# The first three batches' order of work in a two-layer conditioned transformer

**Profile.** One profiled execution on the slowest core, in us unless ns is written; L12 is line 12 of the kernel. 1 busy time (PEld: TensorE's weight loads), 2 busy tenths in 40 slices (PEclk: granted clock), 3 DMA queues, 4 the chain that ended last, 5 costly groups with the idle time before them and its releaser, 6 DMA issues.

```text
span 176.5 us, 5028 instructions
## 1 busy us (share of the span) xinstructions
PE 159.5 (90%) x1823; PEld 129.2 (73%) x1823; DVE 114.3 (65%) x307; ACT 117.6 (67%) x237; POOL 95.0 (54%) x259
## 2 busy tenths in 40 slices
PE   7998988999898999879897989999999999888993
PEld 6575876777786767668675878878787767677893
DVE  6669478896796765345165987977977775433222
ACT  3346578898798866673566656978899667664220
POOL 8469578668542758644777353566454425440000
PEclk9999999999999999999999999999999999999999
DMA  5939513134233200045000002330330000000111
GB/s 138 302 126 241 210 25 100 59 104 90 84 100 107 97 4 2 4 126 189 0 0 0 6 0 61 119 96 14 100 102 4 0 4 0 4 0 19 34 35 51
DMA packets 10134, 12.15 MB, mean 69 GB/s; under 512 B 878, under 2 KB 9718, under 8 KB 10110
## 3 DMA queue, kind: packets, MB, share of 16 engines
q1 hardware_dynamic: 9790, 11.76, 22.5%
q10 hardware_dynamic: 320, 0.07, 0.2%
HBM read 11.01 MB, written 0.81 MB: 67 GB/s over the span
## 4 chain that ended last, share of the span: by engine, by line
PE 60%; DVE 17%; POOL 8%; issue 7%; ACT 6%; POOLq 0%; DVEq 0%; ACTq 0%
DVE nm L721 9%; PE S L1045 8%; PE S L931 8%; PE bank L999 8%; PE bank L1063 8%; PE bank L1028 4%; PE bank L878 4%; PE bank L899 3%; ACT Pr L506 3%; PE S L872 3%; PE bank L983 3%; PE bank L889 3%; PE bank L911 2%; PE bank L1014 2%; POOL rstd L377 2%
## 5 line engine op out<-in xcount | busy, mean ns | idle before, releaser
L721 DVE TENSOR_REDUCE nm<-S 128x8 f32<-128x1024 f32 x32 | 38.8, 1218 | 2.8 <-PE S L922 2.3
L506 ACT ACTIVATE Pr<-S 128x1024 f32<-128x1024 f32 x32 | 32.8, 1026 | 3.5 <-PE S L931 3.2
L393 POOL TENSOR_TENSOR HS<-hf,HS 128x128 fp32r<-128x128 f32 x29 | 13.3, 459 | 35.2 <-ACT HS L464 35.1
L931 PE MATMUL S<-Q2T,KT 32*128 32x128 f32 x256 | 21.1, 282 | 4.1 <-DVE nm L721 3.0
L931 PEld LDWEIGHTS S<-Q2T,KT 32*128 32x128 f32 x256 | 16.9, 185 | 10.3 <-ACT Pr L506 7.0
L1063 PE MATMUL bank<-w,GE 128*128 128x144 f32 (+1 forms) x160 | 22.7, 289 | 1.0 <-DVE HS L686 0.9
L1045 PE MATMUL S<-HTM,w 128*128 128x512 f32 x80 | 23.0, 413 | 0.1
L1063 PEld LDWEIGHTS bank<-w,GE 128*128 128x128 f32 (+1 forms) x160 | 21.1, 190 | 2.2 <-ACT GE L536 1.4
L922 PE MATMUL S<-KT,Q1T 27*128 27x128 f32 x256 | 19.8, 283 | 0.5 <-DVE KT L715 0.5
L999 PE MATMUL bank<-Pr,V 128*32 128x128 f32 x512 | 18.3, 277 | 1.2 <-ACT Pr L506 1.0
L377 POOL TENSOR_TENSOR rstd<-veps,mhalf 128x1 f32<-128x1 f32 x32 | 17.8, 556 | 2.7
(11 more groups left out here) (103 smaller groups left out, 330.6 us busy)
## 6 DMA issues: line engine op xcount, KB each, us to landing
MOD<-ada_scratch SPq DMA_DIRECT2D x12, 432.0 KB, 3.7
MOD<-ada_scratch SPq DMA_DIRECT2D x2, 864.0 KB, 6.9
wada<-in_w_ada SPq DMA_DIRECT2D x4, 216.0 KB, 4.4
raw<-in_w_fc SPq DMA_DIRECT2D x2, 288.0 KB
w<-in_w_fc SPq DMA_DIRECT2D x2, 288.0 KB
out_x<-X SPq DMA_DIRECT2D x8, 72.0 KB, 1.6
raw_q<-in_w_qkv SPq DMA_DIRECT2D x2, 216.0 KB
X<-in_x SPq DMA_DIRECT2D x1, 360.0 KB, 5.4
```

The source lines that it names most:

```text
L393: nc.gpsimd.tensor_tensor(hs[:, LO_A:LO_A + P], h[:, 0:P], hs[:, 0:P].bitcast(F32), ALU.subtract)
L506: nc.scalar.activation(Pr[:, half * HALF:(half + 1) * HALF], S2[:], ACT.Exp, scale=SCALE).then_inc(exp_done[half], 1)
L721: nc.vector.tensor_reduce(nm[:, n % 2, half * H // 2:(half + 1) * H // 2], s1_bank(b, half)[:].rearrange("p (h t) -> p h t", t=T), AX.X, A ...
L931: last = nc.tensor.matmul(S2[:, k * BANK + g * T:k * BANK + (g + 1) * T], KT[r, n % 3, c], Q2T[r, c], start=True, stop=True)
```

**Timings so far.**

- time, median of 3 runs: 178.86 us (178.30 to 179.44)
- profiled execution: its time, its span: 178.4 us, 176.5 us
- busy: PE, PE weight load: 159.5 us (90%), 129.2 us (73%)
- busy: ACT, DVE, POOL: 117.6 us (67%), 114.3 us (65%), 95.0 us (54%)
- chain that ended last: PE 60%, DVE 17%, POOL 8%, issue 7%, ACT 6%
- mean granted TensorE clock: 0.998

**Computes.**

```python
# two layers like this one, B, T, C = 8, 128, 144; H = 16 heads of D = 9; F = 576
def layer(x, c, ...):
    ada = silu(c) @ W_ada + b_ada                        # (8, 864)
    shift_a, scale_a, gate_a, shift_m, scale_m, gate_m = split(ada, 6)
    h = layernorm(x) * (1 + scale_a) + shift_a
    q, k, v = split(h @ W_qkv + b_qkv, 3)                # 16 heads each
    attn = softmax(q @ k.T / sqrt(9))                    # 128 x 128 per head
    x = x + gate_a * ((attn @ v) @ W_proj + b_proj)
    h = layernorm(x) * (1 + scale_m) + shift_m
    x = x + gate_m * (gelu(h @ W_1 + b_1) @ W_2 + b_2)   # 144 -> 576 -> 144
    return x
```

**Patch.** Only the prologue is rearranged; every later slot keeps its code. The load of the second and third batch of x goes ahead of the second half of W_ada. The second batch's statistics begin before the first batch's low part, and its low part moves from GpSimd to VectorE. Its transposes write to another PSUM bank (ht_bank) and stand, with its qkv, before the first scores on TensorE; the first layer's ada columns stand behind the first transposes instead of ahead of them. The low part of its QK stands between the two first row maxima, and its K is copied out by ScalarE instead of VectorE. The initialisation of o moves from VectorE to GpSimd. There are eight zero products in front instead of nine, and three, instead of one, before the first transposes.

```diff
--- before.py
+++ after.py
@@ -186,6 +186,9 @@
         def fc2_bank(l, b):
             return b7 if l == L - 1 and b % 2 else b4
 
+        def ht_bank(q):
+            return fc1_bank[3] if q == 1 else b5
+
         def s1_bank(b, half):
             return S2 if b == 0 and half == 1 else S1
 
@@ -299,9 +302,9 @@
             load(wada[0:R + 2, 0, 1, :], w_ada[0, P:, :], wada_rest_in[0])
             sp.wait_ge(cleared, 2)
             load_qkv(0)
+            load(X[:, 1:FIRST_NORMS, :], x[1:FIRST_NORMS, :, :].rearrange("b t c -> t b c"), x_in[1])
             load_ada(0, 1)
-            for k, (b0, b1) in enumerate(((1, FIRST_NORMS), (FIRST_NORMS, B))):
-                load(X[:, b0:b1, :], x[b0:b1, :, :].rearrange("b t c -> t b c"), x_in[k + 1])
+            load(X[:, FIRST_NORMS:B, :], x[FIRST_NORMS:B, :, :].rearrange("b t c -> t b c"), x_in[2])
             sp.wait_ge(wada_cleared, 2)
             load(wada[0:R + 2, 1, 1, :], w_ada[1, P:, :], wada_rest_in[1])
             for half in range(2):
@@ -422,11 +425,12 @@
             for l in range(L):
                 nc.gpsimd.memset(wada[:, l, 1, :], 0.0).then_inc(wada_cleared, 1)
             link(nc.gpsimd.memset(V[:], 0.0))
+            link(nc.gpsimd.memset(o[:], 0.0))
+            nc.gpsimd.memset(o[:, C:C + 1], 1.0)
             nc.gpsimd.memset(V[:].rearrange("p a (h r) -> p (a h) r", r=HP)[:, :, D:D + 1], 1.0).then_inc(pool_cleared, 1)
             inv_std(0)
             low_weights_first()
             inv_std(1)
-            low_part(1)
             inv_std(2)
             pool.wait_ge(const_in, 16)
             low_weights(0, 0, raw_1, w1[:, 0, :, :], MT * P, w1_hi, w1_ready)
@@ -467,7 +471,7 @@
                 act.wait_ge(t1_done, q + 1)
                 if n > 0:
                     act.wait_ge(qkv_done, n)
-                nc.scalar.copy(HT[:].rearrange("p k t -> p (k t)"), b5[:, 0:3 * T]).then_inc(ht_evac, 1)
+                nc.scalar.copy(HT[:].rearrange("p k t -> p (k t)"), ht_bank(q)[:, 0:3 * T]).then_inc(ht_evac, 1)
 
             def split_qkv(n):
                 act.wait_ge(qkv_done, n + 1)
@@ -597,18 +601,19 @@
                 high_weights(part, 0, raw_q, wq, 3 * C, raw_q_in, wq_hi)
             act.wait_ge(dve_cleared, 1)
             high_part(0)
+            evac_ht(0, 0)
             finish_ada(0)
-            evac_ht(0, 0)
             high_part(1)
             act.wait_ge(pool_cleared, 1)
             split_qkv(0)
+            evac_ht(1, 1)
             high_weights(0, 0, raw_1, w1[:, 0, :, :], MT * P, raw_1_in, w1_hi)
             evac_q1(0)
-            evac_ht(1, 1)
             high_part(2)
+            split_qkv(1)
             high_weights(1, 0, raw_1, w1[:, 0, :, :], MT * P, raw_1_in, w1_hi)
-            split_qkv(1)
             finish_ada(1)
+            evac_kt(1)
             evac_q1(1)
             evac_ht(2, 2)
             evac_q2(0)
@@ -662,7 +667,7 @@
                                                in1=MOD2[:, b, 0:C],
                                                op0=ALU.mult, op1=ALU.add).then_inc(h_ready, 1)
 
-            def modulate_first(q):
+            def scale_first(q):
 
                 k, bank = q % 2, first_mods_bank[q]
                 dve.wait_ge(stats_done, q + 1)
@@ -670,6 +675,10 @@
                 link(nc.vector.scalar_tensor_tensor(out=h1m[:, k, :], in0=X[:, q, :], scalar=mv[:, k, 0:1],
                                                     in1=bank[:, C:2 * C],
                                                     op0=ALU.subtract, op1=ALU.mult))
+
+            def shift_first(q):
+
+                k, bank = q % 2, first_mods_bank[q]
                 dve.wait_ge(rstd_done, q + 1)
                 if q >= 2:
                     dve.wait_ge(hs_lo, q - 1)
@@ -831,23 +840,26 @@
             dve.wait_ge(const_in, 16)
             nc.vector.tensor_copy(ident_r[:], ident).then_inc(ident_ready, 1)
             link(nc.vector.tensor_scalar(neg_low[:], low_row, -1.0, None, ALU.mult))
-            modulate_first(0)
+            scale_first(0)
+            shift_first(0)
+            dve.wait_ge(x_in[1], 16)
+            link(nc.vector.bn_stats(bst[:, 1, :], X[:, 1, :]))
             low_part(0)
-            stats(0, 1)
+            nc.vector.bn_aggr(mv[:, 1, :], bst[:, 1, :]).then_inc(stats_done, 1)
             low_weights_first()
-            modulate_first(1)
+            scale_first(1)
+            shift_first(1)
             stats(0, 2)
+            low_part(1)
             low_qk(0)
-            modulate_first(2)
+            scale_first(2)
             evac_kt(0)
-            link(nc.vector.memset(o[:], 0.0))
-            nc.vector.memset(o[:, C:C + 1], 1.0)
+            shift_first(2)
             stats(0, 3)
             neg_max(0, 0, 0)
+            low_qk(1)
             neg_max(0, 0, 1)
-            low_qk(1)
             split_max(0)
-            evac_kt(1)
             for l in range(L):
                 for i in range(LAST + 1):
                     slot(l, i)
@@ -875,7 +887,7 @@
             def transpose_h(q):
                 pe.wait_ge(hs_lo, q + 1)
                 for k in range(3):
-                    last = nc.tensor.transpose(b5[:, k * T:(k + 1) * T].bitcast(F32R),
+                    last = nc.tensor.transpose(ht_bank(q)[:, k * T:(k + 1) * T].bitcast(F32R),
                                                HS[:, q % 2, k * P:(k + 1) * P], ident_r[:])
                 last.then_inc(t1_done, 1)
 
@@ -1146,34 +1158,33 @@
                         values(i - 1, n - 1, half)
 
             pe.wait_ge(warm_ready, 1)
-            spare = fc1_bank[3]
-            keep_warm(spare, 9)
+            spare = fc1_bank[2]
+            keep_warm(spare, 8)
             pe.wait_ge(silu_done, 1)
             first_mods(0)
             first_mods(1)
-            ada_columns(0)
-            keep_warm(spare, 1)
+            keep_warm(spare, 3)
             pe.wait_ge(ident_ready, 1)
             transpose_h(0)
-            keep_warm(spare, 2)
+            ada_columns(0)
             qkv(0, 0, 0, 0)
             first_mods(2)
+            transpose_h(1)
             keep_warm(spare, 2)
             transpose_k(0, 0, 0)
             transpose_q(0, 0)
-            transpose_h(1)
+            pe.wait_ge(lo_done, 1)
+            qkv(0, 1, 1, 1)
             first_scores(0)
             pe.wait_ge(h_ready, 3)
-            keep_warm(b4, 1)
-            qkv(0, 1, 1, 1)
             ada_columns(1)
             keep_warm(b6, 3)
             transpose_k(0, 1, 1)
             transpose_q(1, 1)
             pe.wait_ge(lo_done, 2)
             transpose_h(2)
-            pe.wait_ge(max_done[1], 1)
-            keep_warm(spare, 2)
+            pe.wait_ge(kt_evac, 2)
+            keep_warm(b6, 2)
             transpose_q2(0, 0)
             pair_y(0, 0)
             qkv(0, 2, 2, 2)
```

**Predicted.** It took a chain through small steps of all four engines, ending in the second batch's first row maximum at 20.10 us, as the bound; 1.0 us less there, 0.9 counted: 178.86 - 0.9 = 177.96, predicted 178.0 us, range 176.9 to 179.0 us.

**Effect.** Faster: a run takes 0.66% less time than it did.

The kernel after takes 177.63 us, median of 19 runs (177.19 to 180.59), against 178.85 us (178.30 to 180.17, 19 runs) before: the ratio is 0.9934, with a 95% interval of 0.991 to 0.9958. The profiled execution took 177.63 us with a span of 175.8 us, 0.7 us less than the span of before.

A forecast was written before the change was run, and what follows sets the result against it.

The forecast's parts named there:

- The mechanism: Prologue: second QK's low part between the two maxima ends at 16.2 instead of 17.45 us; second batch's maximum 1.0 us earlier.
- the start of the first scores: TensorE, prologue: scores start at about 13.9 us against 14.03 us, gaining 0.1 to 0.2 us, although the second qkv precedes them.
- one zero product less as a gain of 0.3 us: Front of the kernel: one zero product less may let the modulation products start 0.3 us sooner.
- split_max at 17.8 us: Prologue: split_max ends the wait, at 14.6 + 2.34 + 0.45 + 0.4, giving 17.8 us.
- the 1.0 us forecast in the prologue: Second batch's first row maximum starts at about 19.1 us instead of 20.10 us; 0.9 us of that is counted.
- The terms that the prediction names from 17.8 us on: Behind split_max: Q2 transposes (0.45 us) and scores (0.66 us), then the maximum starts at about 19.1 us.
- that the prologue is the whole gain: Gain up to the second batch's first maximum should reach the end; 0.9 us of its 1.0 us is counted.
- The danger named: Ada columns delay the store and MOD loads by 1.2 us, holding back the fourth batch: about 179.6 us.

**Why the prediction was right in its time, and where its steps missed.**

The forecast was 178.0 us, 0.9 us below before; measured were 177.63 us and 1.2 us (178.85 to 177.63), so the change was within 1%, as held likeliest. The mechanism was the one forecast, but it gave less than half of its forecast size, and gains that were not forecast made up for the rest. That the sum came out near is in part luck.

- **The main cause is the one forecast.** The gain arises between the first batch's first row maximum and the second batch's. That stretch takes 5.35 us before (5.35 us in a second trace) and 4.79 us after (4.78 us). It needs two parts of the change together. With the second batch's K copied out by VectorE again, and TensorE kept at work, the stretch was 5.37 us and the kernel took 178.28 us, the time of before (ratio 1.0003). With only the second qkv put back behind the first scores it was 5.36 us and 178.24 us; at full clock that is 0.66 us more than the kernel after, of the 1.06 us that lie between before and after. K on ScalarE takes the copy out of VectorE's row, and the early qkv lets the low part of QK go between the maxima without a wait; with one of them missing, the other gains nothing in the stretch. The place of the low part was not varied by itself.
- **Missed: the start of the first scores.** The prediction had 13.9 us, a gain of 0.1 to 0.2 us; they started at 14.22 us, 0.19 us later than before. It laid the cost on the second qkv, now in front of the scores. But that holds them hardly at all: they start 0.17 us after Q1 is copied out, and with the second qkv put back behind them 0.15 us after it. The cost lies with the ada columns, now behind the first transposes (9.15 to 10.09 us): with TensorE busy on them, the first qkv starts 0.28 us after its operand HT is ready, at 10.02 us, instead of 0.14 us, at 9.83 us. From the end of the first low part to the first maximum both traces of before show 6.15 and 6.13 us, and those of after 6.27 and 6.29 us.
- **Missed: one zero product less as a gain of 0.3 us.** The modulation products did start 0.31 us earlier, at 5.07 us, and the four of the first batch ended 0.20 us later. With nine zero products the kernel took 177.61 us at full clock against 177.56 us: no difference. In that trace the modulation products were through early and the first hf ended 0.52 us sooner, but the first low part only 0.14 us: it ran beside GpSimd's subtractions of W_qkv, which follow the landing of that load. In six traces (two of before, two of after, one with nine zero products, one of before with the loads reordered) these subtractions ended at 8.15 to 8.98 us and the low part 0.11 to 0.50 us behind them.
- **Missed: split_max at 17.8 us.** The two small operations that turn the row maxima into columns of QK ended at 18.42 us. A third of a microsecond of that is VectorE's copy of 16 columns, 0.52 us instead of 0.17 us, held by GpSimd's subtraction of W_fc1's low part. With two of the five pieces of that subtraction put later, the copy took 0.18 us and the stretch 4.52 us. The other 0.3 us is the late scores. The two together are why the third maximum, the first of the second batch, came at 19.71 us and not at 19.1 us: of the 1.0 us forecast in the prologue, 0.39 us arrived. The terms that the prediction names from 17.8 us on add up to 18.9 us, not 19.1 us; the 0.2 us without a name is there, as 1.29 us lie between the end of split_max and the maximum.
- **Missed: that the prologue is the whole gain.** What is gained there does reach the end: of the 0.70 us between the traces, 0.40 us stand at the first exponential and 0.46 us at the fifteenth. But 0.11 us come between the fifteenth and the sixteenth (3.17 us apart before, 3.18 us in its second trace, 3.06 us after), and 0.11 us between the twenty-third and the twenty-fifth (6.18 and 6.17 us apart before, 6.07 us after). Neither follows from the shorter stretch: with the second qkv put back, and the stretch as long as before, they were 3.05 and 6.06 us. In the latter GpSimd's modulation started 0.04 us before VectorE's small operation and held it for 0.3 us; after the change they start together and it isn't held. For the former the traces show VectorE idle for 0.18 us behind its reciprocal before and not after; what that idle time waits for stays open.
- **The danger named did not come true, but it stood close.** The prediction had the kernel slower if the loads of MOD came 1.2 us later. They were issued at 13.79 us instead of 12.39 us, and GpSimd's product with MOD started at 20.11 us, 0.74 us later than before, but only 0.07 us after the operation ahead of it: it waited for no load, since GpSimd was itself late. The fourth batch's HS cast still started 0.4 us earlier than before. In two other traces the product did wait for the load: 0.98 us with GpSimd's subtraction cut in two, where the granted clock then fell to 0.50, and 0.9 us with the second qkv put back.
- **Still open:** the traces account for 0.7 us, the medians at full clock for 0.9 to 1.06 us. The traced execution of before, at 178.4 us, is itself 0.2 us quicker than its median. The load order alone changed nothing that shows (ratio 0.9997). The first maximum comes 0.47 us apart in the two traces of before and 0.18 us apart in those of after; how much of the difference such spread makes, two traces of each don't settle.

**What to carry to other kernels.**

Where two queues take turns, look for the pair of moves: moving the producer forward is worth nothing while the consumer's engine is taken, and freeing that engine is worth nothing while the producer is late; here taking back either of the two gave back all 0.56 us of the stretch. Count a VectorE operation at its usual length only if no GpSimd tensor operation runs beside it, the smallest ones above all. A load that comes later may be hidden only because the engine that needs it is late too: with GpSimd 0.6 us earlier and the loads 0.6 us later, the load of MOD showed as a wait of 0.98 us. When a wait is put ahead of filler products, ask what TensorE does during that wait: 1.37 us of idle time there cost over 5 us.

**What the runs showed of the hardware that was not expected.**

- **A short idle stretch can cost the clock.** TensorE was idle for 1.37 us from about 17.4 us, and the granted clock then stood at 0.50 for some 13 us, in a kernel that took 184.19 us; the same copy with filler products in the gap kept 1.00 and took 178.28 us. With two GpSimd pieces of 0.87 us together put later, behind a wait of 0.98 us for a load, TensorE was idle for 0.76 us ahead of 23.20 us, and the granted clock was 0.50 from 26 to 30 us.
- **The rate in front varies, and the row of the granted clock doesn't show it.** Two zero products in front took 1.05 us where three took 1.06 us later. The eight first modulation products took 2.18 and 2.34 us in the two traces of before, 2.69 and 2.21 us in those of after, and 4.21 us in that of a variant with the same front, all with a granted clock of 1.00 in the rows. The page "TensorE: Matmul & The Clock Gate" of the Trainium skill (Part 1) says that the number of products at the low clock at the start of a kernel varies from run to run; these traces agree in that the products' pace varies.
- **Hundredths of a microsecond decide who is held.** With nine zero products in front, VectorE's hf at 68.08 us took 0.37 us where it takes 0.64 us before and 0.66 us after, while GpSimd's HS beside it took 0.64 us instead of 0.46 us; the sixteenth exponential came 0.3 us sooner behind the fifteenth. The profile has VectorE ahead each time, by 0.05 us there, 0.01 us before and 0.04 us after, so the recorded starts don't tell which of the two will hold the other.
